# Relation layers of a graph network: TensorE waits per slot of pairs for the gathers it needs, and turning moves out of the rounds after the last gather

**Profile.** How to read it: one execution, slowest core, us unless ns; L and a number is a source line. 1 busy time by engine, 2 the same in 40 slices (tenths; PEclk the granted TensorE clock), 3 DMA queues, 4 the chain that set the end, 5 groups by cost and what they waited for, 6 DMA issues and landing times.

```text
span 6190.1 us, 111403 instructions
## 1 busy us (share of the span) xinstructions
PE 4600.4 (74%) x40722; PEld 4047.5 (65%) x40723; DVE 1925.4 (31%) x3633; ACT 1180.2 (19%) x2171; POOL 2340.9 (38%) x2361
## 2 busy tenths in 40 slices
PE   4777767659797555555855545549999999999998
PEld 3554544449785444444544434439999999999998
DVE  7766666640314222222322222242111111111112
ACT  1023456740012111111311111100000000000000
POOL 4777776400003777777177777730000000000000
PEclk7878877879898767777867676759999999999999
DMA  3223333326334323322423233316666666666664
GB/s 75 54 67 71 77 87 96 84 84 192 130 125 158 79 70 79 79 72 77 162 69 80 72 77 79 80 26 222 198 199 200 197 198 200 199 198 199 200 198 151
DMA packets 424817, 767.23 MB, mean 124 GB/s; under 512 B 163654, under 2 KB 299245, under 8 KB 424589
## 3 DMA queue, kind: packets, MB, share of 16 engines
q1 hardware_dynamic: 215580, 532.64, 27.1%
q0 software_dynamic: 75072, 115.46, 8.5%
q10 hardware_dynamic: 134064, 118.02, 6.3%
HBM read 643.89 MB, written 122.02 MB: 124 GB/s over the span
## 4 chain that ended last, share of the span: by engine, by line
PE 49%; POOL 23%; DVE 15%; issue 10%; DMA 1%; ACT 1%; SPq 0%; DVEq 0%; ACTq 0%; POOLq 0%
PE bank L1040 39%; POOL rows L580 23%; PE bank L861 4%; DVE h_transposed L1356 4%; PE bank L1021 2%; DVE onehot L1330 2%; DVE h_transposed L1358 2%; DVE own_term L1356 1%; DVE rows L1340 1%; PE bank L981 1%; DVE rows L1348 1%; DMA rows<-relation_table,relation_rows_of_tiles 1%; DVE edge_features_T L1323 1%; PE bank L853 1%; DVE own_term L1358 1%
## 5 line engine op out<-in xcount | busy, mean ns | idle before, releaser
L580 POOL DMA_INDIRECT rows<-relation_table,relation_rows_of_tiles x1564 | 1547.2, 989 | 1371.7 <-DMA relation_table<-staging 895.7
L1040 PE MATMUL bank<-own_term,h_transposed 128*128 128x192 f16 x16464 | 1378.2, 247 | 43.1 <-DMA h_transposed<-edge_counts_T 32.2
L1040 PEld LDWEIGHTS bank<-own_term,h_transposed 128*128 128x128 fp8e4 x16464 | 1364.8, 98 | 44.5 <-issue 43.6
L1040 PE MATMUL bank<-own_term,staging 128*128 128x192 f16 x12348 | 1032.4, 246 | 0.0
L1040 PEld LDWEIGHTS bank<-own_term,staging 128*128 128x128 fp8e4 x12348 | 1020.0, 98 | 0.0
L580 POOL DMA_INDIRECT rows<-node_table,table_rows_of_tiles x782 | 790.4, 1011 | 385.9 <-issue 223.7
L976 PE MATMUL bank<-column_numbers,no_row 128*128 128x384 f16 x416 | 149.2, 456 | 950.9 <-issue 946.6
L1483 DVE TENSOR_TENSOR edge_sums<-edge_sums,bank 128x768 f32 x208 | 198.5, 954 | 1665.2 <-PE bank L981 1665.2
L981 PEld LDWEIGHTS bank<-rows,onehot 128*128 128x128 f32 x3328 | 637.8, 294 | 65.1 <-issue 64.4
L976 PEld LDWEIGHTS bank<-column_numbers,no_row 128*128 128x128 f16 x416 | 28.0, 102 | 991.1 <-issue 991.1
L981 PE MATMUL bank<-rows,onehot 128*128 x3328 | 653.9, 380 | 0.0
(11 more groups left out here) (254 smaller groups left out, 3069.2 us busy)
## 6 DMA issues: line engine op xcount, KB each, us to landing
h_transposed<-edge_counts SPq DMA_DIRECT2D x280, 784.0 KB, 4.2
staging<-edge_counts SPq DMA_DIRECT2D x210, 784.0 KB, 4.2
h_transposed<-edge_counts_T SPq DMA_DIRECT2D x56, 784.0 KB, 4.2
edge_counts_T<-staging ACTq DMA_DIRECT2D x49, 784.0 KB, 3.9
staging<-edge_counts_T ACTq DMA_DIRECT2D x49, 784.0 KB, 5.3
edge_counts<-staging ACTq DMA_DIRECT2D x49, 784.0 KB
staging<-edge_counts_T SPq DMA_DIRECT2D x42, 784.0 KB, 4.3
rows<-relation_table,relation_rows_of_tiles POOLq DMA_INDIRECT x1564
```

The source lines that it names most:

```text
L580: pool.indirect_dma_start(out=row_at[:, t % RING, 0:D], out_offset=None, in_=source, in_offset=at(ap=index[:, t:t + 1], axis=0)).then_inc( ...
L1040: last = nc.tensor.matmul(banks[j][:, 0:2 * D], slots[c][:, at:at + P], z[:, c * SB + i, :], start=(c == 0 and i == 0), stop=(c == SG - 1 ...
```

**Old kernel.**

| what | value |
|---|---|
| time before, median of 3 runs | 6198.07 us (6195.37 to 6202.22) |
| the profiled execution's own time | 6192.14 us |
| its span | 6190.1 us |
| TensorE (PE) matmul busy | 4600.4 us (74%) |
| VectorE (DVE) busy | 1925.4 us (31%) |
| ScalarE (ACT) busy | 1180.2 us (19%) |
| GpSimd (POOL) busy | 2340.9 us (38%) |
| gathers of the relation layers, L580, 1564 of them | 1547.2 us busy, 989 ns each |
| mean granted TensorE clock | 0.842 of full speed |

**Computes.**

```python
in_deg = segment_sum(ones, dst); node_norm = 1 / max(in_deg, 1) (0 where no edge arrives)
for l in range(2):
    transformed = einsum('nbi,rbio->rnbo', h.reshape(N, 8, 12), weights[l]).reshape(8, N, 96)
    msg = transformed[etype, src] * node_norm[dst][:, None]
    agg = segment_sum(msg, dst, N)
    h_new = agg + h @ loop_w[l] + bias[l]
    h = relu(h_new) if l == 0 else h_new
```

**Modification.** A slot of pairs no longer waits for the slot of gathers with its own number. VectorE puts one more number per slot into TensorE's table: the slot of gathers in which the tile of the slot's last pair lies. SyncE follows the four gather semaphores in order and counts a new semaphore, `landed`, up by one per slot of gathers; TensorE waits for it. GpSimd waits in a relation layer until slot G-4 has landed before it starts slot G, so that the counts of a semaphore stay in order. Turning is done in full rounds alone: the first layer's last full round turns two rows (25 rows in all), and the second layer's 24 full rounds turn one each.

```diff
-NUM = 2 * GT + len(WAITS)
+NUM = 2 * GT + len(WAITS) + 1
...
             for l in range(2):
                 relation_rows(l)
+                for G in range(GS):
+                    sp.wait_ge(gathered[G % 4], 16 * ((1 + l) * gathers_in(G % 4) + sum(tiles_of(k) for k in range(G % 4, G + 1, 4))))
+                    sp.sem_inc(landed, 1)
...
                     if need:
                         pool.wait_ge(pairs_done, need)
+                    if n and G >= 4:
+                        pool.wait_ge(landed, (n - 1) * GS + G - 3)
...
-            with act.Fori(0, ROUNDS) as row:
+            with act.Fori(0, FULL_ROUNDS + 1) as row:
                 keep_turned(row)
             transform(0, 1)
-            with act.Fori(0, NB - 1 - ROUNDS) as i:
-                keep_turned(i + ROUNDS)
+            with act.Fori(0, NB - 2 - FULL_ROUNDS) as i:
+                keep_turned(i + (FULL_ROUNDS + 1))
...
-            def sum_near(n, r0, G, g):
-
-                v = values_of(pe, pe_numbers, G * NUM, 2 * GT, 0, (1 << 24) - 1)
+            def sum_near(n, l, G, g):
+
+                v = values_of(pe, pe_numbers, G * NUM, NUM, 0, (1 << 24) - 1)
+                need = nc.s_assert_within(v[NUM - 1] & 127, 1, GS, skip_runtime_bounds_check_because=known)
...
+                pe.wait_ge(landed, need + l * GS)
+                pe.sem_inc(begun, 1)
                 pe.wait_ge(sum_added, n + 1)
...
-            def near_slot(l, G, g, arrived):
-                if arrived is not None:
-                    pe.wait_ge(gathered[g], arrived)
-                sum_near(l * PS + G, l, G, g)
-
             def near_round(l, it, also=None):
                 for g in range(4):
-                    near_slot(l, it * 4 + g, g, (1 + l) * gathers_in(g) * 16 + (it + 1) * (16 * GT))
+                    sum_near(it * 4 + (g + l * PS), l, it * 4 + g, g)
...
-            def near_end(l, also):
+            def near_end(l):
                 for G in range(4 * FULL_ROUNDS, PS):
-                    near_slot(l, G, G % 4, (2 + l) * gathers_in(G % 4) * 16 if G < GS else None)
-                    also(G)
+                    sum_near(l * PS + G, l, G, G % 4)
...
-            with pe.Fori(0, FULL_ROUNDS) as row:
+            with pe.Fori(0, FULL_ROUNDS - 1) as row:
                 near_round(0, row, lambda g: turn(row, g))
-            near_end(0, lambda G: turn(G // 4, G % 4))
+
+            def last_turns(g):
+                for i in range(2 * g, 2 * g + 2):
+                    turn(FULL_ROUNDS - 1 + i // 4, i % 4)
+            near_round(0, FULL_ROUNDS - 1, last_turns)
+            near_end(0)
             transform(0, 1)
-            rest = NB - ROUNDS
-            with pe.Fori(0, rest) as i:
-                near_round(1, i, lambda g: turn(i + ROUNDS, g))
-            for it in range(rest, FULL_ROUNDS):
-                near_round(1, it)
-            near_end(1, lambda G: None)
+            with pe.Fori(0, FULL_ROUNDS) as i:
+                near_round(1, i, lambda g: turn(i + (FULL_ROUNDS + 1), g))
+            near_end(1)
...
+            then(V.tensor_copy(i_row, t_row0))
+            then(V.tensor_scalar(i_row, i_row, 3, None, ALU.logical_shift_right))
+            then(V.tensor_scalar(numbers[:, :, NUM - 1], of_slot(i_row)[:, :, GT - 1], float(GS - 1), 1.0, ALU.min, ALU.add))
```

More of the change, by code:

```diff
@@ L37 @@
 FULL_ROUNDS = GS // 4
+assert 2 * FULL_ROUNDS + 1 == NB
 RING = 72
@@ L341, in build @@
         gathered = [sem(f"gathered{i}") for i in range(4)]
+        landed = sem("landed")
         onehot_ready = sem("onehot_ready")
@@ L873, in pair_slot @@
             def pair_slot(G, g, arrived=None):
-                v = values_of(pe, pe_numbers, G * NUM, NUM, 0, (1 << 24) - 1)
+                v = values_of(pe, pe_numbers, G * NUM, NUM - 1, 0, (1 << 24) - 1)
                 at = [nc.s_assert_within(v[k] & (4 * BANK * 2 - 1), 0, (IN_FLIGHT - 1) * CELL, skip_runtime_bounds_check_because=known)
```

**Predicted.** GpSimd's gathers were taken to bound the relation layers, leaving tails of 71.6 us, of which 65 could be saved. Less costs of 4, under 1 and about 2 us, net 58 us less: 6140 us, range 6118 to 6165.

**Effect.** Change in run time: -2.1%.

| | time, median | ratio to before, 95% interval |
|---|---|---|
| before | 6196.72 us (6195.15 to 6202.22) | |
| after | 6061.93 us (6059.46 to 6067.39) | 0.9785 (0.9774 to 0.9797) |

The profiled execution took 6067.39 us, its span is 6065.4 us.

What follows compares the result with a forecast made beforehand.

Steps and rivals of the forecast that it cites:

- What the change can take is the tail.: Relation layers: an earlier TensorE makes no gather earlier; only pairs still unsummed after the last gather lands can be saved.
- GpSimd sets the pace in the relation layers, so only the ends behind the last gather can be won.: Relation layers: GpSimd issues a gather every 1.24 us and waited for TensorE's pairs only 7.6 us in all.
- 71.6 us in the two ends, less 7 for a slot still running: 65.: Relation layers' ends: tails of 41.9 and 29.7 us, less about 3.5 us a layer for a running slot, save 65.
- Six more slots take about 5 us each.: Second relation layer's end: six slots without turning, about 5 us each, follow the last gather in a 29.7 us tail.
- One more wait of GpSimd, 4 us; the hop through SyncE, under 1; three VectorE steps, 2.: Costs: GpSimd wait 0.02 to 0.03 us for 188 slots, 4 us; SyncE hop under 1; VectorE table steps about 2.
- GpSimd stops at each slot for 0.4 us: 6212 us.: Relation layers: GpSimd's `landed` wait costs 75 us over 188 slots, time about 6212 us; chance of slower 0.04.

**Why the prediction was wrong.**

The main cause of the measured 134.8 us is one that the prediction did not look for: the change makes each row of TensorE's table 80 bytes long instead of 76. With that alone, and nothing else of the change, the kernel took 6106.0 us, 90.8 us less than before. With everything else of the change but rows of 84 bytes it took 6139.2 us, 57.6 us less. The two add up to 148.4; together they gave 134.8, since both shorten the same ends of the relation layers (36.2 and 69.1 us alone, 79.9 together). The cause is the load of a row into TensorE's registers: where rows start at multiples of 16 bytes, its median in the first stage fell from 4.50 to 1.84 us.

- **"What the change can take is the tail."** This step, that nothing but the pairs left after the last gather can become shorter, failed. The forecast counted only what the diff does to waits in the relation layers and put the longer row at nothing, without a reason. But TensorE loads its row of numbers in every slot of the first stage too, before a product that VectorE waits for. With rows of 76 bytes 32 of 96 such products started 0.4 us or more late, 41.8 us in all, never in a slot whose row starts at a multiple of 16 bytes, and each started 0.15 to 0.17 us after its load had ended; with rows of 80 bytes none was late. The stage's gathers took 50.6 us less, and the stretch behind them 6.4 us less.
- **GpSimd sets the pace in the relation layers, so only the ends behind the last gather can be won.** Right within these layers. The stretches from first to last gather became 4.8 and 5.9 us longer, not shorter, and the ends 47.0 and 32.9 us shorter.
- **71.6 us in the two ends, less 7 for a slot still running: 65.** The mechanism is right and the size depends on the rows. With rows of 84 bytes the two ends shrank by 40.7 and 28.4 us, 69.1 together, and the kernel took 6139.2 us where 6140 was forecast. That nearness is partly luck: the ends gave 4 us more than the 65, and the layers' gathers took 15.2 us longer where the forecast's costs were 7. With rows of 80 bytes the ends shrank by 79.9 us: only one slot starts behind the last gather of the second layer, and two with rows of 84 bytes, whose loads took 4.74 us instead of 1.36.
- **Six more slots take about 5 us each.** That was a reading of slow loads (3.80 us each, against 1.11 from rows of 80 bytes). With 80-byte rows and the wait put back to the slot's own number, they took 3.1 to 4.0 us each, the ends 21.2 and 19.7 us more, and the kernel 6083.8 us.
- **One more wait of GpSimd, 4 us; the hop through SyncE, under 1; three VectorE steps, 2.** The first gather of the program starts 1.5 us later (71.8 to 73.3), behind the three VectorE steps. The hop was not measured by itself. The 4 us were a guess: the profile has 0.6 us in which GpSimd waited for SyncE's count. The 10.7 us that the gathers' stretches grew are not that wait: with the same wait but a later TensorE they took 11.7 and 11.8 us less than after, and without the wait, with the longer row alone, they took 4.6 and 0.3 us more than before.
- **GpSimd stops at each slot for 0.4 us: 6212 us.** This way to the other side did not happen; the 0.6 us are all that the relation layers show.
- The second half of the change, turning only in rounds with gathers, had no price of its own in the forecast, and none was found: undone, the kernel took 6067.1 us against 6061.9, with overlapping intervals.

The strongest rival for the first stage was the code: another place of the instructions, or the three VectorE steps ahead of it. The Trainium skill, "Runtime: NRT & Kernel Launch", section "Instruction fetch mechanics", says that a taken branch whose target is out of reach costs a stall for fetching instructions. The runs speak against it here: the first slot of each round, the one behind the loop's branch, was never late, and the old kernel with an unused number per row, whose list of TensorE instructions is unchanged, lost all 41.8 us of lateness. Nor was it code moved by the change: with all of the change in place and rows of 84 bytes, 45.6 us of lateness came back.

That a third of the products were late, and not all behind an unaligned row, follows from the loads' times: VectorE's step ends 3.5 to 5.7 us after the load has begun, 4.5 in the median, and a load of 4.50 us is often over by then. What stays open: 34 of the 78 unaligned loads of the first stage took longer than 4.6 us, up to 6.24, and 26 late products stand behind such loads; what lengthened them was not found. Nor was it found why, in the relation layers after, the loads in the first slot of each round have a median of 3.28 us and the others 1.36, nor why the gathers are 15 ns shorter on average when TensorE starts later.

**What to carry to other kernels.**

A table from which an engine loads its registers can be part of the critical path wherever the engine's next product is awaited: give its rows a length that keeps every row at a multiple of 16 bytes, or test the length by itself. When a diff changes the stride of a shared table, list every stage that reads the table before pricing the change. An idle time put down to "issue" that comes at irregular places, in front of the same line, can be the engine's own register work; look up the durations of its register loads, and see whether they follow the loop's index.

**What the runs showed of the hardware.**

- A load of 16 to 20 numbers into TensorE's registers takes 2.5 to 3.5 times as long from a row that does not start at a multiple of 16 bytes. Median durations of the loads (of aligned rows with 20 numbers, without the first slot of each round, which differs):

| numbers | aligned row | unaligned row |
|---|---|---|
| 16 (relation layers, rows of 80 and 76 bytes) | 1.11 us | 3.80 us |
| 19 (first stage, before) | 1.84 us | 4.51 us |
| 20 (relation layers, rows of 80 and 84 bytes) | 1.36 us | 4.74 us |

- All three offsets, 4, 8 and 12 bytes past a multiple of 16, cost the same within 0.01 us in the relation layers (rows of 76 and of 84 bytes). Unaligned, the figures are 237 ns for each number. Aligned, four numbers more cost 0.25 us, as if four that fill 16 bytes were fetched in one step. By that, 19 numbers would take an estimated 1.82 us (1.11, and three single ones at 237 ns), and 1.84 was measured; so 20 numbers can be cheaper than 19, which no run tried in one stage.
- The Trainium skill, "Runtime: NRT & Kernel Launch", section "Instruction fetch mechanics", gives about 200 ns per register for loads of registers, which the page describes as loads from HBM; for 20 numbers that would be an estimated 4.0 us. The table here lies in SBUF: the 237 ns of its unaligned rows come near that figure, the 68 ns of its aligned rows (1.36 us for 20) do not, and the measurement decides.
- At the same length of the products (0.80 us for the two that clear the bank), slots with 20 numbers followed each other 6.8 to 6.9 us apart with 2.6 to 2.75 us of idle time with rows of 84 bytes, and 3.95 us apart without idle time with rows of 80.
- The first stage won more (50.6 us) than the lateness that was counted in it (41.8). Its products of edge features also became shorter, 780 ns on average before and 745 ns after, at the same work; from 100 to 1100 us the mean granted clock was 0.80 and 0.81 of full speed. Whether the shorter gaps raised it was not isolated.
